# Reordering gates, weight halves and closing products in a mixture-of-experts stage on one core

### Which function is being tuned?

```python
xf = layernorm(x).reshape(T, H)              # T = 4096 tokens, H = 1024
scores = softmax(xf @ w_cls.T)               # 64 choices, 32 of them experts
topk_idx = top_k(scores + bias, 8)
buf[e, pos] = xf[token]                      # per expert, up to CAP = 512 tokens
g, u = split(buf @ w_gate_up[e])             # 1024 -> 2 x 512
act = silu(g) * u
y = act @ w_down[e]                          # 512 -> 1024
out = sum over the token's experts of w * y  # w: its normed, scaled scores
x = x + tanh(g_ffn) * out
```

### What does the change do?

On both engines the loop over the four blocks is split. Blocks 0 and 1 stay as they were. For blocks 2 and 3, VectorE now takes both gates, then both low parts, and then the low halves of the next expert's chunk 0; those of chunk 1 go between the copies of transposed pieces, after pieces 1 and 5. ScalarE makes one high half of chunk 0 inside each of blocks 2 and 3, and those of chunk 1 after the first and the second pair of output copies. In `closing` on TensorE all four products of row block 0 now run first, and pieces 2 and 3 are transposed after them. The amount of work on every engine is unchanged.

```diff
@@ ScalarE, step2
-                for j in range(FB):
+                for j in range(2):
                     silu(e, j)
-                    for h in range(2):
-                        if h == 1:
-                            act_hi(e, j)
-                        if j < 2:
-                            gu_hi(e, j + 2, h)
-                        elif not last:
-                            gu_hi(e + 1, j - 2, h)
-                    if j < 2:
-                        dn_hi(e, j)
+                    gu_hi(e, j + 2, 0)
+                    act_hi(e, j)
+                    gu_hi(e, j + 2, 1)
+                    dn_hi(e, j)
+                for j in range(2, FB):
+                    silu(e, j)
+                    if not last:
+                        gu_hi(e + 1, 0, j - 2)
+                    act_hi(e, j)
                 act.wait_ge(slots_in[par], 8 * e + 16 if par == 0 else 8 * (e + 1))
                 for i in range(CT):
                     for n2 in range(2):
                         y_out(e, par, i, n2)
+                    if i < 2 and not last:
+                        gu_hi(e + 1, 1, i)
@@ VectorE, step2
-                for j in range(FB):
+                for j in range(2):
                     gate_up(e, j)
+                    gu_lo(e, j + 2, 0)
+                    act_lo(e, j)
+                    gu_lo(e, j + 2, 1)
+                    dn_lo(e, j)
+                gate_up(e, 2)
+                gate_up(e, 3)
+                act_lo(e, 2)
+                act_lo(e, 3)
+                if not last:
                     for h in range(2):
-                        if h == 1:
-                            act_lo(e, j)
-                        if j < 2:
-                            gu_lo(e, j + 2, h)
-                        elif not last:
-                            gu_lo(e + 1, j - 2, h)
-                    if j < 2:
-                        dn_lo(e, j)
-                if not last:
+                        gu_lo(e + 1, 0, h)
                     for u in range(8):
                         take_t(e + 1, u)
+                        if u in (1, 5):
+                            gu_lo(e + 1, 1, u // 4)
@@ TensorE, closing
                 for k in range(FB):
                     pe.wait_ge(alo_ready, FB * e + k + 1)
                     mm = down_part(0, 0, k)
-                    if not last and k < 2:
-                        t_rows(e + 1, 2 + k)
                 mm.then_inc(y_full, 1)
+                if not last:
+                    for u in (2, 3):
+                        t_rows(e + 1, u)
```

### Where does the old version spend its time?

The page is one execution under the profiler, slowest core; times in us unless marked ns, Lnnn a source line. Parts: engine busy times, 40 slices in busy tenths (PEclk is TensorE's granted clock), DMA queues, the critical chain, the costliest instruction groups (busy, mean ns, idle before and its releaser), DMA issues.

```text
span 2376.0 us, 43844 instructions
## 1 busy us (share of the span) xinstructions
PE 2088.9 (88%) x14528; PEld 1216.4 (51%) x14529; DVE 1439.8 (61%) x2432; ACT 1213.2 (51%) x1798; POOL 981.2 (41%) x1224
## 2 busy tenths in 40 slices
PE   4999899998998439999999899899889799979967
PEld 2455554454554214456556565644646666454454
DVE  4788888888885723346446554633645766344373
ACT  3687777776765303335445443533544655343363
POOL 2127788877887550124224142211412342130142
PEclk7999999999998769999999999999999999999988
DMA  5478776676663733667867875946775887774573
GB/s 133 115 197 173 170 182 154 172 192 151 160 151 106 195 108 107 160 152 194 218 168 169 211 199 139 276 135 156 197 216 146 220 218 207 187 206 120 145 174 78
DMA packets 557528, 401.42 MB, mean 169 GB/s; under 512 B 211030, under 2 KB 478422, under 8 KB 557456
## 3 DMA queue, kind: packets, MB, share of 16 engines
q1 hardware_dynamic: 512400, 328.45, 51.6%
q0 software_dynamic: 45056, 72.09, 14.2%
HBM read 310.94 MB, written 101.06 MB: 173 GB/s over the span
## 4 chain that ended last, share of the span: by engine, by line
PE 62%; DVE 15%; issue 12%; ACT 4%; POOL 3%; another core or an unknown queue 2%; DMA 1%; DVEq 1%; SPq 0%; ACTq 0%; POOLq 0%
PE psum L1455 28%; PE psum L1464 18%; DVE mx L1007 6%; PE psum L1342 5%; PE psum L1314 3%; PE psum L1440 3%; PE psum L1327 2%; ACT wdn L854 2%; POOL lists L667 2%; DVE stats L972 2%; DVE a L1233 1%; PE psum L1355 1%; PE psum L1366 1%; DVE wgu L1145 1%
## 5 line engine op out<-in xcount | busy, mean ns | idle before, releaser
L1455 PE MATMUL psum<-xgt,wgu 128*128 128x256 f16 (+3 forms) x6144 | 869.9, 304 | 44.4 <-DVE wgu L1145 20.7
L1455 PEld LDWEIGHTS psum<-xgt,wgu 128*128 128x128 f16 x6144 | 555.6, 100 | 357.4 <-issue 32.2
L718 POOL TENSOR_TENSOR spare<-spare 128x1 f32<-128x1 f32 x160 | 95.5, 597 | 1020.8 <-PE psum L1464 488.0
L1464 PE MATMUL psum<-wdn,apair 128*128 128x512 f16 x1944 | 458.5, 387 | 52.3 <-ACT ys L923 36.1
L1007 DVE TENSOR_REDUCE mx<-psum 128x2 f32<-128x512 f32 x512 | 327.7, 683 | 95.9 <-PE psum L1314 87.8
L1223 DVE COPY xgt<-psum 128x1024 f16<-128x1024 f16 x256 | 167.9, 687 | 298.6 <-PE psum L1440 270.6
L1233 DVE SCALAR_TENSOR_TENSOR a<-psum,sg 128x512 f32<-128x512 f32 x128 | 88.1, 688 | 418.8 <-PE psum L1455 370.7
L923 ACT ACTIVATE ys<-psum,slots 128x512 f32<-128x512 f32 x256 | 162.7, 689 | 314.0 <-PE psum L1464 310.2
L667 POOL DMA_INDIRECT lists<-entry,dest x256 | 270.6, 1057 | 116.5 <-issue 70.6
L1464 PEld LDWEIGHTS psum<-wdn,apair 128*128 128x128 f16 x1944 | 186.5, 99 | 257.3 <-DVE apair L1240 36.8
L1145 DVE SCALAR_TENSOR_TENSOR wgu<-wraw,wgu 128x1024 f16<-128x1024 f32 x256 | 311.1, 1216 | 0.0
(11 more groups left out here) (148 smaller groups left out, 1913.9 us busy)
## 6 DMA issues: line engine op xcount, KB each, us to landing
wraw<-in_L_ffn_w_gate_up_dram SPq DMA_DIRECT2D x256, 512.0 KB
wraw<-in_L_ffn_w_down_dram SPq DMA_DIRECT2D x128, 512.0 KB
x<-in_x_dram SPq DMA_DIRECT2D x16, 1024.0 KB
qs<-qh SPq DMA_DIRECT2D x256, 64.0 KB
xr<-in_x_dram SPq DMA_DIRECT2D x16, 1024.0 KB
out_dram<-x SPq DMA_DIRECT2D x16, 1024.0 KB
pairs<-xs SPq DMA_DIRECT2D x16, 1024.0 KB
qs<-ql SPq DMA_DIRECT2D x128, 64.0 KB
```

Of the source, the lines that this page charges most:

```text
L1455: mm = pe.matmul(ps_gu[:, s, h, 0:nt * P], w[:, a, k, :], xgt[:, c, k, 0:nt * P], start=(k == 0 and (a, c) == (0, 0)), stop=(k == KB - 1 a ...
L1464: mm = pe.matmul(psum[:, Y_BANK[i] + n2, :], apair[:, o, k, c * P:(c + 1) * P], w[:, a, k, :], start=(k == 0 and (a, o) == (0, 0)), stop=( ...
```

### What were the times without the change?

| | before |
|---|---|
| median of 3 runs | 2375.28 us (2371.12 to 2378.74) |
| the profiled execution | 2377.76 us, span 2376.0 us |
| PE (TensorE) busy | 2088.9 us, 88% of the span |
| DVE (VectorE) busy | 1439.8 us, 61% |
| ACT (ScalarE) busy | 1213.2 us, 51% |
| POOL (GpSimd) busy | 981.2 us, 41% |
| gate/up products, L1455 | 869.9 us, 6144 matmuls |
| down products, L1464 | 458.5 us, 1944 matmuls |

### Faster or slower?

Slower: a run takes 1.4% more time than it did.

The changed kernel takes 2408.97 us (median of 6 runs, 2403.93 to 2411.96); the kernel before, run beside it, takes 2374.76 us (median of 6, 2371.12 to 2378.74). The ratio is 1.0142, 95% interval 1.0127 to 1.0158: 34.2 us slower. The profiled execution took 2408.82 us, with a span of 2407.1 us.

What follows compares the result with a forecast made beforehand. TensorE was taken to bound most of the 32 experts' passes. The terms +26 + 9.5 + 1 - 15 gave +21.5 us, so 2396 us, 8 in 10 between 2384 and 2407; slower by over 0.3%: 0.89.

Steps and rivals of the forecast that it cites:

- main cause: Down products wait for low part of block 2 behind gate 3: 26 us in three/four-block passes, 9.5 us in two-block ones.
- One-block passes: ScalarE's first output copy comes earlier, so closing begins 2.3 us sooner; seven passes give back about 15 us.
- the transposes moved behind the products are the same work: In TensorE's closing, transposing pieces 2 and 3 after the products is the same work; no gain or loss booked.
- The small term: VectorE's weight half between copies of pieces 5 and 6 lengthens four-block passes' wait about 0.15 us, 1 us over nine.
- The way to the other side: One-block passes gain 5 us each, TensorE's clock staying higher: sum +1.5, about 2377 us; within 0.3%: 0.07, faster: 0.04.

### Why was the prediction wrong in size?

The forecast was slower by 21.5 us (2396 us, 8 in 10 from 2384 to 2407); the kernel became slower by 34.2 us, at 2408.97 us, just above the range. The direction and the main cause held; one step left out a cost that nearly every pass pays.

**Main cause, forecast rightly.** The down products of TensorE ask for the low part of activation block 2. VectorE now takes gate 3 first, and gate 3 needs the last gate/up product, so that a part which had been ready in time always comes after it. The prediction put this at 1.7 us in each of fifteen passes with three or four row blocks and at 9.5 us in those with two, 35.5 us in all. Measured in the traces: 25.9 us and 9.0 us, 34.9 us in all. With the old order of gate and low part put back alone the kernel took 2371.55 us instead of 2408.97, and the wait fell from 36.7 to 4.5 us. This swap of two VectorE instructions is as large as the whole slowdown; the costs and gains of the rest of the change come to about nothing together.

**One-block passes, right in mechanism, somewhat too large.** Closing (TensorE's products of row block 0 at the end of a pass) was to start 2.3 us sooner, as ScalarE's first output copy no longer waits behind weight halves: 15 us in seven passes, though seven times 2.3 us is 16.1. It started 2.46 us sooner in six of the seven, 16.6 us in sum, but the passes as a whole became only 12.3 us shorter. New idle time behind the last transposes took part of it back (1.23 us in the first of these passes).

**The step that failed: "the transposes moved behind the products are the same work."** The work is the same, but what is last ahead of the opening, the next pass's first products, is not. Six long products had run straight into the opening's; now 16 short transposes stand there, and TensorE idles 0.16 to 0.50 us behind them in the passes with two to four blocks. From closing to the next gate/up product the 24 of them that another pass follows took 13.9 us more (1.8 us of it in the first), where the prediction had 1 us. With these pieces (2 and 3 of the next expert's tokens) transposed ahead of the last two of the four product groups, so that the last work is long again, the idle time was gone and the kernel took 2400.97 us.

What fills the gap stands in the records of TensorE's sequencer (PEldq), which the profile does not count as busy: the branch back at the loop's end, the load of the token count and two branches on it. In the pass of the timeline with the 0.33 us gap (ns of one as least/median/most, then the first and last start in us):

```profile
L1555 PEldq COMPARE_BRANCH  x1: 234/234/234, 1685.6 to 1685.6; - x1
...
L1540 PEldq TENSOR_LOAD <-filled x1: 308/308/308, 1686.1 to 1686.1; - x1
...
L1541 PEldq COMPARE_BRANCH  x1: 88/88/88, 1686.8 to 1686.8; - x1
...
L1542 PEldq COMPARE_BRANCH  x1: 218/218/218, 1686.9 to 1686.9; - x1
```

From the branch at 1685.6 us to the opening's first product at 1687.31 the sequencer needs 1.7 us; the work queued before it, the 16 transposes last, ends at 1686.98, after 1.4 us, and the rest is the gap. So it is in every wide pass inside the loop: the way takes 1.54 to 1.87 us, and the queued work lasts 1.32 to 1.38 us of it. With the old closing, or with the transposes ahead of the last two products, the queued work lasts at least as long as the way, and there is no gap. In four one-block passes the 16 transposes themselves had waited 0.18 us for VectorE's copies; then only 0.5 us of work was left when the sequencer came to the loop's end, the same way took 1.6 to 1.7 us, and the gap was 1.08 to 1.23 us. No run took a branch or the load away, so their single shares of the way are known only by their records. The Trainium skill, page "Advanced Engine Details and Errata", section "Control Flow Timing", gives about 108 ns for a compare-and-branch; the three in this pass took 234, 88 and 218 ns, and the measurement decides. The output copies that the trace names as releaser in some of these gaps are not the cause: the opening asks for the first two of the pass, and in the first one-block pass these ended at 1371.88 us, 5 us ahead of it.

**What the closing's new order gives.** The new order, with all four products ahead of the transposes, was to bring neither gain nor loss. It has both. With the old closing in the changed kernel (piece 2 transposed after the first group, piece 3 after the second) the passes with two to four blocks got their time back, but the time was 2405.88 us, only 3 us less, as the one-block passes lost 10.5 us: the transpose of piece 2 came after one product, found VectorE still busy with 2.35 us of weight halves ahead of the copy of piece 0, and held TensorE for 2.13 us. So the one-block gain that the prediction booked to the earlier output copies needs the moved transposes too. With both the gate order and the closing put back closing still began 16.1 us sooner in the seven passes, but the way from there on took 16.6 us more; the gain vanished, and the kernel took 2371.05 us, within 0.2% of before.

**The small term.** The weight half that VectorE now makes between the copies of pieces 5 and 6 was to add 0.15 us to the wait ahead of a four-block pass; that wait went from 1.12 to 1.26 us.

**The way to the other side.** The prediction's way to a kernel that is not slower was a gain of 5 us in each one-block pass, with a higher clock. The clock did rise: from the last gate/up product to the next pass's first, the granted clock was 0.80 before and 1.00 after (of 2.4 GHz) in the first one-block pass, as these stretches show (columns: us, busy us of PE, PEld, DVE, ACT, POOL, granted clock, DMA share, GB/s; before, then after).

```profile
1351.00:1368.00 17.00, 10.39 (x76) 6.12 (x74) 13.55 (x16) 10.18 (x16) 1.00 (x2) 0.80 0.99 289
```

```profile
1367.00:1379.40 12.40, 8.04 (x65) 4.38 (x63) 10.61 (x15) 8.51 (x13) 0.98 (x2) 1.00 1.05 313
```

It rose so in four of the six passes looked at, and the passes still gained 1.8 us each, not 5. From closing on VectorE is busy for 7.57 of the 8.00 us in the first of them (1371.4 to 1379.4 us), and 1.23 us are the new gap; that these hold it and not the speed of matmuls is read from the trace and was not tried. The Trainium skill, page "TensorE: Matmul & The Clock Gate", section "Why this matters for your kernels", says that idle gaps between bursts of matmuls, if they are long enough, bring TensorE back to half its clock; the trace agrees, with three matmuls at 1.46 us behind the 5.09 us wait and twelve at 2.76 us, 0.69 for three, behind the 2.62 us one.

### What carries over to other kernels?

Before two instructions of a helper engine change places, look at which one the busiest engine waits for: a part that has long been ready must not be put behind one that needs the last result of the same stage. Where TensorE passes a loop end or a branch, read from the sequencer's records how long the way through it takes (1.5 to 1.9 us here), leave work of that length queued last, and put short transposes earlier. A gain from an earlier start lasts only if the next thing that TensorE asks for is early as well, so follow the chain to the start of the next pass before booking it.

### What did the runs show that was not expected?

- The gap behind short work at the loop's end: 0.33 us behind 16 transposes, none behind six products of about 0.22 us each, in the same kernel otherwise. TensorE's queue covered 1.4 us of a way of 1.7 us in the one and all of it in the other.
- In four of the seven one-block passes the same gap is 1.08 to 1.23 us, as TensorE's queue there held only 0.5 us of work when its sequencer came to the loop's end. With six products last it is at most 0.16 us in those passes inside the loop, but for one with 0.30 us.
- Going into the loop after the first pass and out of it ahead of the last one, TensorE idled 3 to 7 us in every kernel, before included. In the changed kernel the sequencer's records have branches of 3.4 to 5.7 us there, where those inside the loop take 0.07 to 0.24 us.
- The stage ahead of the experts, the same in all kernels, ended at 872.3 to 879.6 us in six single profiled executions. A difference of up to 7 us between two profiled spans can come from there, so parts of the expert stage were compared and not the spans.
